# The last tile's embeddings looked up in parts of 32 samples, and the split of the tables subtracted in shorter pieces

### What does this kernel compute?

```
e = stack([tbl_f[ids[:, f]] for f in range(27)], axis=1)      # 512 x 27 x 128
dot = einsum('bnd,bmd->bnm', e, e)
z = the 351 entries of dot with i < j                           # 512 x 351
h = concatenate([z, dense_ctx], axis=1)                         # 512 x 367
h = relu(h @ W_top1 + b_top1)                                   # 512 x 512
h = relu(h @ W_top2 + b_top2)                                   # 512 x 256
y = h @ W_top3                                                  # 512 x 1
```

### What was edited?

Samples within each tile are reordered on the host so that the quarter `part` of a tile holds the samples of `gram` part `part`, and `embT` is laid out by these parts. For tile 3 alone, the first group is now one gather (the 17th table, all 128 samples), and each of the other four groups holds all 16 remaining tables for 32 samples: four gathers of 128 rows, each of 32 rows from four tables, out of one table that joins the 16. Its row numbers are ids plus each table's first row, added on VectorE ahead of the packing of tile 0. The number of gathers, 17 for a tile, and the 128 rows of each stay the same. A `gram` part of tile 3 waits for its own group alone. The order of steps changes accordingly, the transposed features of tiles 2 and 3 go to a bank of `picked`, and the subtraction for `lo` is made in pieces of 256 columns where it took whole tables (512 to 1,280 columns).

```diff
+def lookups_of(t, g):
+    if t < LAST:
+        return LOOKUP_GROUPS[g]
+    return list(range(MIXED, NL)) if g == 0 else [(g - 1, x) for x in range(MIXED // SIDE)]
...
     steps(1, ("layer3",))
-    transpose(len(lookups))
     gram(3, 0)
+    transpose()
     steps(2, ("features",))
     gram(3, 1)
     steps(2, ("layer1", 0))
+    transpose()
+    steps(2, ("layer1", 1))
     gram(3, 2)
-    steps(2, ("layer1", 1))
+    transpose()
+    steps(2, ("layer2", 0))
     gram(3, 3)
     steps(3, ("pack",))
-    steps(2, ("layer2", 0), ("layer2", 1), ("layer3",))
+    steps(2, ("layer2", 1), ("layer3",))
...
+        def features_bank(t):
+            return picked[:, t % 2, 0:K1 * P] if t >= 2 else mlp[:, 0, 0:K1 * P]
...
+            sp.dma_start(mixed_sb[:, 0, :], ids_mixed).then_inc(mixed_in, 16)
+            sp.dma_start(mixed_sb[:, 1, :], first_rows).then_inc(mixed_in, 16)
...
-                for g, group in enumerate(LOOKUP_GROUPS):
+                for g in range(NG):
...
+                    if t == LAST and g == 1:
+                        pool.wait_ge(mixed_done, 1)
+                    for x, which in enumerate(lookups_of(t, g)):
+                        if t == LAST and g:
+                            table = mixed_tables
+                            at = which[0] * (MIXED // SIDE) + which[1]
+                            rows = mixed_sb[:, 2, at:at + 1]
...
-                    dve.tensor_tensor(lo[:, table_columns(k, first, last)],
-                                      raw[:, k % RAW_RING, first * DIM:last * DIM],
-                                      hi[:, table_columns(k, first, last)], ALU.subtract).then_inc(lo_done, 1)
+                    for c in range(first, last, 2):
+                        left = dve.tensor_tensor(lo[:, table_columns(k, c, c + 2)],
+                                                 raw[:, k % RAW_RING, c * DIM:(c + 2) * DIM],
+                                                 hi[:, table_columns(k, c, c + 2)], ALU.subtract)
+                    left.then_inc(lo_done, 1)
...
+                    if t == 0:
+                        dve.wait_ge(mixed_in, 32)
+                        dve.tensor_tensor(mixed_sb[:, 2, :], mixed_sb[:, 0, :], mixed_sb[:, 1, :], ALU.add
+                                          ).then_inc(mixed_done, 1)
...
-                        pe.wait_ge(lookups_read, NG * (t + 1))
+                        if t < LAST:
+                            pe.wait_ge(lookups_read, NG * (t + 1))
+                    if t == LAST:
+                        pe.wait_ge(lookups_read, NG * LAST + 2 + part)
...
-                    if t:
+                    if t == 1:
                         pe.wait_ge(y_done, t)
...
+                    if t >= 2 and half == 0:
+                        pe.wait_ge(y_done, t)
```

More of the change, by code:

```diff
@@ L74 @@
 PARTS = 4
+RUN = QUAD // PARTS
+LAST = TILES - 1
+MIXED = NL // SIDE * SIDE
+assert NL - MIXED <= PER_BANK and MIXED // SIDE == PER_BANK and NG == PARTS + 1
 WIDTH = 4
@@ L126, with by_part @@
 UNIT_LOOKUPS = [1, 0, 1, 1, 1, 1, 2]
+def by_part(ids):
+    return ids.reshape(TILES, SIDE, PARTS, RUN, -1).transpose(0, 2, 1, 3, 4).reshape(BATCH, -1)
+def lookups_of(t, g):
+    if t < LAST:
+        return LOOKUP_GROUPS[g]
+    return list(range(MIXED, NL)) if g == 0 else [(g - 1, x) for x in range(MIXED // SIDE)]
 def feature_rows():
@@ L233, with tower @@
 SCHEDULE = schedule()
-def tower(nc, dense, ids, ids_rows, tables, w1, b1, w2, b2, w3, out):
+def tower(nc, dense, ids, ids_rows, ids_mixed, first_rows, tables, mixed_tables, w1, b1, w2, b2, w3, out):
     with ExitStack() as ctx:
@@ L245, in sem @@
             return ctx.enter_context(nc.semaphore(name))
-        ids_sb = sb("ids_sb", [P, TILES, NF], INT32)
+        ids_sb = sb("ids_sb", [P, TILES, NL], INT32)
+        mixed_sb = sb("mixed_sb", [P, 3, PARTS * MIXED // SIDE], INT32)
         rows_sb = sb("rows_sb", [P, ROWS_RING, PER_BANK, DIM])
-        embT = sb("embT", [P, TILES, P * NF + QUAD - NF])
+        embT = sb("embT", [P, TILES, PARTS, QUAD * NF + QUAD - NF])
         identity = sb("identity", [P, P])
@@ L289, in tower @@
         number_done = sem("number_done")
+        mixed_in = sem("mixed_in")
+        mixed_done = sem("mixed_done")
         negated = sem("negated")
@@ L313, in tower, with samples @@
         y_done = sem("y_done")
-        def samples(t):
-            return embT[:, t, 0:P * NF].rearrange("p (s f) -> p s f", f=NF)
+        def samples(t0, t1):
+            return embT[:, t0:t1, :, 0:QUAD * NF].rearrange("p t i (s f) -> p (t i) s f", f=NF)
         def gram_entries(half):
             return gram[:, half, 0:NF * HALF].rearrange("p (j g) -> p j g", g=HALF)
+        def features_bank(t):
+            return picked[:, t % 2, 0:K1 * P] if t >= 2 else mlp[:, 0, 0:K1 * P]
         SETUP = len(SIZES) + 2
@@ L392, in _ @@
                         pool.wait_ge(transposed, n - ROWS_RING + 1)
-                    for x, slot in enumerate(group):
-                        f = LOOKED_UP[slot]
+                    if t == LAST and g == 1:
[5 more added lines that the diff above has]
+                            rows = mixed_sb[:, 2, at:at + 1]
+                        else:
+                            table = tables[LOOKED_UP[which]]
+                            rows = ids_sb[:, t, which:which + 1]
                         pool.indirect_dma_start(
-                            rows_sb[:, n % ROWS_RING, x, :], None, tables[f],
-                            bass.IndirectOffsetOnAxis(ap=ids_sb[:, t, f:f + 1], axis=0),
+                            rows_sb[:, n % ROWS_RING, x, :], None, table,
+                            bass.IndirectOffsetOnAxis(ap=rows, axis=0),
                         ).then_inc(gathered[t][g], 16)
@@ L417, in read_selected, with read_lookups @@
                 t0, t1 = first // P, (first + count) // P
[L418 to L421, removed]
-                else:
[L423 to L432, removed]
+                act.activation(samples(t0, t1)[:, :, :, slot:slot + n],
+                               picked[:, u % 2, :].rearrange("p (k i s) -> p i s k", k=n, s=QUAD),
+                               ACT.Copy).then_inc(selected_read, 1)
+            def read_lookups(t, g):
+                group = lookups_of(t, g)
+                arrived = rowsT[:, (t * NG + g) % 2, 0:len(group) * P]
+                act.wait_ge(transposed, t * NG + g + 1)
+                if t == LAST and g:
+                    act.activation(samples(t, t + 1)[:, g - 1, :, 0:MIXED], arrived.rearrange("p (f s) -> p s f", s=QUAD),
+                                   ACT.Copy).then_inc(lookups_read, 1)
+                else:
+                    act.activation(samples(t, t + 1)[:, :, :, group[0]:group[-1] + 1],
+                                   arrived.rearrange("p (f i s) -> p i s f", i=PARTS, s=QUAD),
+                                   ACT.Copy).then_inc(lookups_read, 1)
             def onehots_act(u):
@@ L480, in _ @@
                         act.wait_ge(l1_full, 2 * t)
-                    act.activation(featsT[:, :], mlp[:, 0, 0:K1 * P], ACT.Copy).then_inc(featsT_done, 1)
+                    act.activation(featsT[:, :], features_bank(t), ACT.Copy).then_inc(featsT_done, 1)
                 elif step[0] == "layer1":
@@ L530, in _ @@
                 dve.tensor_copy(number[:, n, 0:chunks], number_i[:, n, 0:chunks]).then_inc(number_done, 1)
-            dve.memset(embT[:, :, P * NF:], 0.0).then_inc(pad_done, 1)
+            dve.memset(embT[:, :, :, QUAD * NF:], 0.0).then_inc(pad_done, 1)
             dve.memset(feats[:, :, FEATURES:K1 * P], 0.0).then_inc(pad_done, 1)
@@ L603, in _ @@
                     n = t * NG + g
-                    pe.wait_ge(gathered[t][g], 16 * len(LOOKUP_GROUPS[g]))
+                    pe.wait_ge(gathered[t][g], 16 * len(lookups_of(t, g)))
                     if n >= 2:
                         pe.wait_ge(lookups_read, n - 1)
-                    for x in range(len(LOOKUP_GROUPS[g])):
+                    for x in range(len(lookups_of(t, g))):
                         last = pe.transpose(rowsT[:, n % 2, x * P:(x + 1) * P],
@@ L622, in _ @@
                         for q in range(SIDE):
-                            at = (q * QUAD + half * HALF + g) * NF
+                            at = (q * RUN + g - first) * NF
                             last = pe.matmul(gram_entries(half)[q * QUAD:(q + 1) * QUAD, :, g],
-                                             embT[:, t, at:at + QUAD], embT[:, t, at:at + NF],
+                                             embT[:, t, part, at:at + QUAD], embT[:, t, part, at:at + NF],
                                              start=True, stop=True)
@@ L641, in _ @@
                         pe.wait_ge(packed, len(PACKING) * t + PACKED_BY[k])
-                        last = pe.transpose(mlp[:, 0, k * P:(k + 1) * P],
+                        last = pe.transpose(features_bank(t)[:, k * P:(k + 1) * P],
```

(15 more changed lines are left out.)

### Where does the old version spend its time?

One profiled execution on the slowest core, in us unless ns is written; L12 is line 12 of the kernel. 1 busy time (PEld: TensorE's weight loads), 2 busy tenths in 40 slices (PEclk: granted clock), 3 DMA queues, 4 the chain that ended last, 5 costly groups with the idle time before them and its releaser, 6 DMA issues.

```text
span 123.8 us, 3669 instructions
## 1 busy us (share of the span) xinstructions
PE 100.3 (81%) x1584; PEld 87.5 (71%) x1584; DVE 57.0 (46%) x167; ACT 67.3 (54%) x118; POOL 76.4 (62%) x76
## 2 busy tenths in 40 slices
PE   4989929897969997999999693499981139999993
PEld 4968718686859976899898592489851028997891
DVE  1679499999999993361000990000080000008000
ACT  5699499999999971940736805033440111142151
POOL 3888888998887878777777988787877700000000
PEclk9999999999999999999999999558997555599999
DMA  1899997888821212121222112121212100000000
GB/s 42 280 319 307 389 370 287 282 237 242 273 62 42 64 50 64 48 66 45 54 57 56 34 26 64 42 65 46 68 44 61 45 21 5 5 0 5 0 0 1
DMA packets 6241, 12.90 MB, mean 104 GB/s; under 512 B 2449, under 2 KB 3217, under 8 KB 6226
## 3 DMA queue, kind: packets, MB, share of 16 engines
q1 hardware_dynamic: 4050, 8.22, 19.7%
q0 software_dynamic: 2176, 4.46, 12.8%
HBM read 12.68 MB, written 0.00 MB: 102 GB/s over the span
## 4 chain that ended last, share of the span: by engine, by line
PE 36%; POOL 32%; issue 15%; DMA 13%; ACT 2%; POOLq 1%; SPq 0%; DVE 0%
POOL rows_sb L395 32%; PE picked L593 10%; DMA raw<-in_tbl 9%; PE picked L597 8%; PE mlp L652 6%; PE mlp L662 3%; PE gram L624 3%; PE rowsT L608 3%; DMA rows_sb<-in_tbl,ids_sb 2%; DMA ids_sb<-in_ids 2%; POOLq L237 1%; PE mlp L642 1%; ACT embT L420 1%; PE rowsT L633 1%; PE mlp L671 1%
## 5 line engine op out<-in xcount | busy, mean ns | idle before, releaser
L395 POOL DMA_INDIRECT rows_sb<-in_tbl,ids_sb x68 | 75.5, 1111 | 21.7 <-issue 20.1
L524 DVE TENSOR_SCALAR onehot<-ids_all,number 128x256 fp32r<-128x256 int16 (+1 forms) x100 | 33.3, 406 | 5.6 <-DMA ids_all<-in_ids_rows 2.8
L593 PE MATMUL picked<-onehot,hi 128*128 128x256 f32 (+1 forms) x100 | 30.1, 327 | 4.6 <-issue 4.3
L597 PE MATMUL picked<-onehot,lo 128*128 128x256 f32 (+1 forms) x100 | 28.7, 313 | 0.2 <-DVE lo L507 0.2
L593 PEld LDWEIGHTS picked<-onehot,hi 128*128 128x128 f32 x100 | 18.9, 189 | 7.7 <-issue 5.7
L608 PE MATMUL rowsT<-identity,rows_sb 128*128 128x128 f32 x68 | 11.8, 301 | 11.2 <-DMA rows_sb<-in_tbl,ids_sb 11.1
L597 PEld LDWEIGHTS picked<-onehot,lo 128*128 128x128 f32 x100 | 18.9, 189 | 1.5 <-DVE lo L507 0.5
L430 ACT ACTIVATE embT<-rowsT 128x384 f32<-128x384 f32 (+1 forms) x20 | 11.5, 596 | 13.7 <-PE rowsT L608 13.7
L545 DVE COPY sums<-gram 128x432 f32<-128x432 f32 x4 | 2.4, 603 | 35.8 <-PE gram L624 35.8
L624 PE MATMUL gram<-embT 128*32 128x27 f32 x1024 | 15.1, 203 | 3.3 <-issue 3.2
L608 PEld LDWEIGHTS rowsT<-identity,rows_sb 128*128 128x128 f32 x68 | 8.5, 152 | 12.8 <-DMA rows_sb<-in_tbl,ids_sb 12.3
(11 more groups left out here) (31 smaller groups left out, 83.0 us busy)
## 6 DMA issues: line engine op xcount, KB each, us to landing
raw<-in_tbl SPq DMA_DIRECT2D x8, 512.0 KB, 4.5
raw<-in_tbl SPq DMA_DIRECT2D x2, 640.0 KB, 5.7
rows_sb<-in_tbl,ids_sb POOLq DMA_INDIRECT x68, 2.5
ids_all<-in_ids_rows SPq DMA_DIRECT2D x1, 768.0 KB, 6.8
w_sb<-in_w SPq DMA_DIRECT2D x1, 768.0 KB, 6.5
w_sb<-in_w SPq DMA_DIRECT2D x1, 512.0 KB, 7.8
ids_all<-in_ids_rows SPq DMA_DIRECT2D x2, 128.0 KB, 3.8
ids_all<-in_ids_rows SPq DMA_DIRECT2D x1, 256.0 KB, 5.6
```

The lines of the kernel that those rows point to most:

```text
L395: pool.indirect_dma_start(rows_sb[:, n % ROWS_RING, x, :], None, tables[f], bass.IndirectOffsetOnAxis(ap=ids_sb[:, t, f:f + 1], axis=0),). ...
L524: made = dve.tensor_scalar(columns[:, y, :], ids_all[:, k, first:first + count], number[:, size, c + y:c + y + 1], None, ALU.is_equal)
L593: pe.matmul(picked[:, u % 2, at:at + count], hi[:, table_columns(k, c, c + 1)], ones[:, x * count:(x + 1) * count], start=(c == 0), stop=F ...
L597: final = pe.matmul(picked[:, u % 2, at:at + count], lo[:, table_columns(k, c, c + 1)], ones[:, x * count:(x + 1) * count], start=False, s ...
```

### How long did it take before?

| | |
|---|---|
| Time, median of 3 runs | 126.48 us |
| Profiled execution, its own time | 125.91 us |
| Its span | 123.8 us |
| TensorE matmul busy | 100.3 us (81%) |
| GpSimd busy, mostly the 68 gathers (L395) | 76.4 us (62%) |
| VectorE, ScalarE busy | 57.0, 67.3 us |
| Chain that ended last: gathers (POOL, L395) | 32% of the span |
| One gather: shortest, median, longest | 0.940, 0.944, 3.723 us, at a pace of one in 1.25 us |
| Last gather: from issue to landing in the chain | 97.90 to 100.36 us |
| Layer 1 of tile 2, 12 matmuls, at 105.35 us and at 108.95 us | 2.98 us and 1.60 us |
| Granted clock from 104 to 107 us and from 109 to 112 us | 0.50 and 1.00 |

### What was expected?

The prediction took GpSimd's gathers and the dependent work behind the last landing as the bound: 126.5 - 8 (work moved ahead) - 2 (shorter subtractions) + 2 (low clock), about 118.5 us, range 114.5 to 122.5.

### What happened to the run time?

The kernel now needs 6.1% less time.

The changed kernel took 117.4 us in the median of 4 executions (116.95 to 122.08), against 125.9 us of the kernel before in the same comparison: a ratio of 0.9391 with an interval of 0.9247 to 0.9535, so 6% faster. The ratios here leave out executions that took over 1.5% longer than the fastest of the same kernel, so they are not the quotients of the medians. Measured once more beside the experiments it took 117.26 us (116.26 to 118.17) against 126.63, a ratio of 0.9335 (0.9218 to 0.9452).

The account below looks back on a forecast made before the run.

Parts of the forecast that it names:

- 8 us saved behind the last landing: Tail after the last gather: product parts, features and layer 1 move into TensorE's wait, about 3 us in place of 10.9.
- 2 us saved because gathers would slip between the shorter subtractions: GpSimd's gathers: if gaps between subtraction pieces let them in, they end 1 to 3 us earlier; counted as 2.
- 2 us lost to a low clock: TensorE's tail: at a low clock layer 1 takes 2.98 us instead of 1.60, losing 2 to 4; counted as 2.
- that stretch as untouched: From VectorE's first copy of the last product to span end: 12.5 us of dependent work, left as it is.
- the four transposes behind the landing at the low clock: TensorE behind the last landing: four transposes remain, 1.12 us at the low clock, within about 3 us left there.
- The rival: Not in the prediction; forecast for moved steps without lookups by parts: level with the changed kernel, 117 to 118.5 us.
- The step that failed: Between VectorE's subtraction pieces: gaps might let a waiting gather in, so gathers end 1 to 3 us earlier.

### Why was the prediction right, and which of its terms were not?

The prediction was 118.5 us (114.5 to 122.5), and 117.4 us was measured. It had three terms: 8 us saved behind the last landing, 2 us saved because gathers would slip between the shorter subtractions, and 2 us lost to a low clock. The first was right in its mechanism and too small, 8 us against 9.4 in the traces. The other two did not come, and cancelled each other; that the number was so near is in part luck.

**The main cause.** What is left to do when the last gather lands became shorter, from 23.4 us to 14.0 in the traces, 9.4 us; the medians differ by 8.5 in one comparison and 9.4 in another. Before, all of tile 3's product, tile 2's features and its layer 1 stood behind that landing, since the first product part waited for all of the tile's lookups and the other steps stood behind it in the list. With lookups by parts, three of the four product parts and these steps run in the time in which TensorE waited: it was busy 3.00 of the 3 us from 95 to 98 us, where it had been busy 0.90. Behind the landing are left four transposes, 0.66 us together, half of layer 2 and one product part of 0.76. VectorE starts on the last product 2.3 us behind the landing in place of 10.9. That is 8.6 us, and the rest up to the end of the span shrank by 0.8 more, as half of tile 2's layer 2 no longer stands ahead of the transposes of the last features: these start 2.8 us behind VectorE's first copy, where it was 3.7. The prediction had taken that stretch as untouched, and the four transposes behind the landing at the low clock, 1.12 us.

**That it is not only the order.** The rival was that moving tile 2's layers forward is enough and lookups by parts bring nothing. With that move alone, and whole-tile lookups, the kernel took 121.26 us, a ratio of 0.9595 (0.949 to 0.970), against 116.84 us and 0.9277 (0.9183 to 0.9372) with lookups by parts as well, their product parts between the steps, and whole subtractions in both. So the move alone brings about half of the gain; the intervals leave room for 37 to 81%. The rest goes with the parts: without them three more product parts stand behind the landing, some 2.3 us at 0.76 each, and TensorE has less to do ahead of it. In the one trace of that kernel it waited 3.12 us there, its clock was 0.50 from 101 to 104 us, and four transposes took 1.12 us; but this was the slowest of four executions, and that the clock costs the others as much is not shown.

**The clock.** The prediction counted 2 us for a clock that is low when the tail begins. In a trace of the changed kernel, of an execution of 116.26 us, the granted clock was 1.00 (2.4 GHz) from 95 us on, and the 24 matmuls of the last layer 1 took 2.94 us, as they had before. The work that was moved forward stands where TensorE waited before, at a clock of 0.50. So the term was not just absent: the moved work also ran faster than it had, 1.60 us for 12 matmuls of layer 1 at 95.51 us where the same step took 2.98. How much of the gain is the clock's is an estimate: at what they take at a clock of 1.00, four transposes (0.66 us), four product parts (0.76 each), the features' transposes (0.49) and two halves of layer 1 (1.60 each) add up to 7.4 us, so the low clock and pauses made up some 3.5 of the 10.9 us between landing and copy. The kernel before with TensorE kept busy by other work in that wait was not run.

**The shorter subtractions.** The prediction said that gaps between pieces of 256 columns would let the gathers in and end them 1 to 3 us earlier. They brought nothing: the last gather starts at 98.00 us in place of 97.90, and with whole subtractions put back the changed kernel took 116.84 us against 117.26, its last gather at 97.95. The step that failed is the gap. Eight pieces run back to back in 2.76 us, and a gather that starts among them waits for all of them and more, 3.07 us. In the kernel before with the pieces alone, two gathers took 6.33 and 9.73 us while VectorE ran on without a break, and the kernel took 137.47 us beside 128.04 of the kernel before, a ratio of 1.0863 (1.0759 to 1.0968). With VectorE made to wait for the end of each piece, which put the pieces about 0.1 us further apart, no gather from 7 to 36 us took over 1.28 us, the last one started at 92.40 us, and the kernel took 119.34 us in place of 126.29, with the old lookups and the old order. So it was right that room for the gathers is worth something, and wrong that shorter instructions make it. Nor must there be a pause: in the changed kernel gathers of 0.94 us passed beside twelve compares (the instructions that make the one-hot columns) that ran without one, and these took 3.76 us, where they took 3.25 beside the gather of 6.33 us that waited.

The Trainium skill, "SBUF — State Buffer", section "Who interferes with whom", says that a VectorE instruction with two inputs in SBUF contends with a GpSimd instruction that reads SBUF, and that the second to issue fully blocks until the first is through. These gathers read their row numbers from SBUF. The traces agree that one blocks, and show that the wait need not end with one instruction: 9.73 us against pieces of 0.43 and compares of 0.36. The same section infers that `tensor_tensor`, the instruction of these subtractions, does not hold up the descriptors of a DMA from GpSimd; here the measurement is otherwise, as a gather of the changed kernel that met subtractions alone, at 12.71 us, took 2.46 us in place of 0.94.

**What stays open.** Why the same pieces cost 8.6% in the kernel before, in one of two sittings on two chips, and nothing in most executions of the changed kernel is not settled. Within the changed kernel too a trace of 122.08 us had gathers of 6.32 and 3.08 us where one of 116.26 us had none over 3.07 up to 36 us. Where a gather starts among VectorE's instructions does not decide it alone: three gathers that began 0.28 to 0.29 us ahead of eight pieces took 3.87, 6.32 and 6.33 us, in executions of 125.32, 122.08 and 137.37 us. The first was through among the compares behind the pieces, the other two waited for all twelve. Neither the lookups by parts without the earlier steps nor the lookups by parts together with the gaps were run.

### What carries over to other kernels?

When the end waits for a row of slow transfers, count what stands behind the last of them, and cut the lookups by samples so that each transfer completes a piece of work rather than a slice of all of it. Here TensorE, with work in that wait, also entered the tail at a granted clock of 1.00 in place of 0.50. Shortening instructions that hold up another engine isn't the same as making room for it: look in the trace where the other engine's instruction ends, and whether a pause between them moves that.

### What did the runs show of the hardware that was not expected?

A gather on GpSimd, 0.94 us when undisturbed, lasted up to 9.73 us while VectorE ran subtractions and compares without a break from 20.90 to 42.72 us, and ended 0.1 us behind the last of them. It does not take subtractions: the kernel before has a gather of 3.72 us at 68.91 beside twelve compares and a copy. Subtractions set about 0.1 us further apart, with VectorE idle for 0.03 us between them, were enough to hold every gather from 7 to 36 us to 1.28 us or less. The kernel before with only the subtractions cut into pieces took 125.32 us at one time, and 136.24 to 138.62 in all six executions of another sitting on another chip.
